# Second-layer routing logits from the transposed normalised rows, square-root factors, shared combine, attention shifted by one group

## The edit

The second layer's routing logits are computed from the transposed normalised rows `xT`, with gamma folded into the gate's weights (`gate1`), beta folded into the bias, and the second factor `rstd2` applied to the logits; the second set of transposes goes. Each reciprocal root is a square root on ScalarE and a reciprocal on VectorE. In both combines ScalarE weights the second result and VectorE adds it. In layer two, `head_products` and what follows are issued a group early, products go into three PSUM banks by q, k and v, and the output of odd blocks goes to a fourth bank. `wqkv`, gamma and beta have buffers of their own and are loaded at the start.

```diff
+QKV = 2
+EXPS = 7
...
+        gate1 = sb("gate1", [P, NE])
+        gbc = sb("gbc", [P, 2])
+        wqkv = sb("wqkv", [P, 3 * D])
+        gb = sb("gb", [P, 2, D])
...
+        q_of, v_of = (work[:, 0, :], work[:, 7, :]), (work[:, 2, :], work[:, 6, :])
...
+        def po_of(l, b):
+
+            return pb[:, 3, 0:D] if l == 1 and b % 2 else po[:, 0:D]
...
+            small += [(gbc[:, 0:1], a["gamma"].rearrange("o d -> d o")), (gbc[:, 1:2], a["beta"].rearrange("o d -> d o"))]
...
+            for dst, src in ((wqkv[:, :], a["wqkv"]), (gb[:, 0, :], a["gamma"].to_broadcast([P, D])),
+                             (gb[:, 1, :], a["beta"].to_broadcast([P, D]))):
+                e.dma_start(dst, src).then_inc(s_late, 16)
...
-                st.seq(e.activation(ntmp[:, :], vare[:, :], ACT.Ln))
-                e.activation(rstd[:, :], ntmp[:, :], ACT.Exp, scale=-0.5).then_inc(s_rstd, 1)
+                e.activation(rstd[:, :], vare[:, :], ACT.Sqrt).then_inc(s_rstd, 1)
+
+            def weight(l, g):
+
+                q = g % BACK
+                e.wait_ge(s_topw, l + 1)
+                e.wait_ge(s_back[q], g // BACK * 32 + (32 + l * (32 * GROUPS // BACK)))
+                for t in range(TG):
+                    at = results(l, 2 * q + 1)[:, t * D:(t + 1) * D]
+                    ins = e.activation(at, at, ACT.Identity, scale=topw[:, 1, col(g * TG + t)])
+                ins.then_inc(s_scl, 1)
...
+                e.copy(res[:, b % RR, :], po_of(l, b)).then_inc(s_res, 1)
...
+            e.wait_ge(s_const, 1)
+            st.seq(e.activation(table[:, :], idf[0:1, 0:1], ACT.Sqrt))
+            for g in range(GROUPS):
+                weight(0, g)
...
-            st.seq(e.activation(tmp2, var2, ACT.Ln))
-            e.activation(rstd2, tmp2, ACT.Exp, scale=-0.5).then_inc(s_rstd, 1)
+            e.activation(rstd2, var2, ACT.Sqrt).then_inc(s_rstd, 1)
...
-            for pair in range(0, GROUPS // 2):
-                for par in range(2):
-                    g = pair * 2 + par
-                    rows_high(1, g)
-                    e.wait_ge(s_xnT, g + (2 * GROUPS + 1))
-                    e.wait_ge(s_lg, g + (GROUPS - 1))
-                    e.copy(xfT(par), turned(par)).then_inc(s_xT, 1)
+            for g in range(GROUPS):
+                rows_high(1, g)
             gate_exp(2)
-
-            def head_input(g):
-                e.wait_ge(s_qkv, g + 1)
-                e.copy(xTg, xT[:, group(g)]).then_inc(s_xg, 1)
 
             def v_out(g):
                 e.wait_ge(s_qkv, g + 2)
-                e.copy(work[:, 2, :].rearrange("p (t c h) -> p t c h", t=TG, c=HD),
-                       pb[:, :, 2 * D:3 * D].rearrange("p t (h c) -> p t c h", c=HD)).then_inc(s_v, 1)
+                if g >= 2:
+                    e.wait_ge(s_tran, g)
+                e.copy(v_of[g % 2].rearrange("p (t c h) -> p t c h", t=TG, c=HD),
+                       pb[:, 2, :].rearrange("p (t h c) -> p t c h", t=TG, c=HD)).then_inc(s_v, 1)
 
             def head_exps(g):
-                for k in range(2):
+                for k, at in enumerate((q_of[g % 2], work[:, 1, :])):
                     e.wait_ge(s_qks, g * 2 + (k + 2))
-                    e.activation(work[:, k, :], work[:, k, :], ACT.Exp).then_inc(s_qke, 1)
+                    e.activation(at, at, ACT.Exp).then_inc(s_qke, 1)
 
             def head_group(g):
                 for i, tick in enumerate(ticks_of(1, g)):
                     blocks_tick(1, tick)
-                    if i == 0:
-                        head_input(g)
-                    if i == 2:
-                        v_out(g)
-                    if i == 4:
-                        head_exps(g)
-
+                    if g + 1 < GROUPS:
+                        if i == QKV + 1:
+                            v_out(g + 1)
+                        if i == EXPS:
+                            head_exps(g + 1)
+
+            e.wait_ge(s_topw, 2)
+            v_out(0)
+            head_exps(0)
             for g in range(GROUPS):
                 head_group(g)
             for tick in range(BLOCKS, BLOCKS + DRAIN):
                 blocks_tick(1, tick)
-            for g in range(0, GROUPS):
-                e.wait_ge(s_x1, g + (GROUPS + BACK + 1))
-                e.dma_start(out[bass.ds(g * GC, GC), :].rearrange("(t p) d -> p t d", p=P),
-                            x[:, bass.ds(g * TG, TG), :]).then_inc(s_out, 16)
+            for g in range(GROUPS + 2):
+                if g < GROUPS:
+                    weight(1, g)
+                if g >= 2:
+                    e.wait_ge(s_x1, g - 2 + (GROUPS + BACK + 1))
+                    e.dma_start(out[bass.ds((g - 2) * GC, GC), :].rearrange("(t p) d -> p t d", p=P),
+                                x[:, bass.ds((g - 2) * TG, TG), :]).then_inc(s_out, 16)
...
+            e.matmul(pb[:, 0, P:P + NE], gbc[:, 1:2].to_broadcast([P, P]), gate[:, 1, :], start=True, stop=True)\
+                .then_inc(s_b1T, 1)
...
-                    e.wait_ge(s_res, at)
-                o = po[:, 0:D]
+                    e.wait_ge(s_res, at - l)
+                o = po_of(l, b)
...
-            for g in range(GROUPS + 1):
-                if g < GROUPS:
-                    e.wait_ge(s_gb, g + 1)
-                    e.wait_ge(s_xT, g + (2 * GROUPS - 1))
-                    to_channels(big, g, turned(g % 2))
                 if g > 0:
-                    e.wait_ge(s_xT, g + 2 * GROUPS)
-                    gate_logits(1, g - 1, xfT((g - 1) % 2))
+                    e.wait_ge(s_xT, g + GROUPS)
+                    gate_logits(1, g - 1, xT)
+            e.wait_ge(s_xT, 2 * GROUPS)
+            gate_logits(1, GROUPS - 1, xT)
             ranks(1)
             e.wait_ge(s_slot, 2)
 
             e.wait_ge(s_late, 48)
 
             def head_products(g):
-                e.wait_ge(s_tran, g + 1)
-                e.wait_ge(s_xg, g + 1)
+                if g > 0:
+                    e.wait_ge(s_qks, 2 * g + 1)
+                    e.wait_ge(s_v, g + 1)
                 for t in range(TG):
-                    ins = e.matmul(pb[:, t, 0:3 * D], xTg[:, t * P:(t + 1) * P], wqkv[:, :], start=True, stop=True)
+                    for k in range(3):
+                        ins = e.matmul(pb[:, k, t * D:(t + 1) * D], xT[:, tile(g, t)], wqkv[:, k * D:(k + 1) * D],
+                                       start=True, stop=True)
                 ins.then_inc(s_qkv, 1)
 
             def head_group(g, expert):
                 for i, tick in enumerate(ticks_of(1, g)):
                     blocks_tick(1, tick, expert)
-                    if i == 1:
-                        head_products(g)
+                    if i == QKV and g + 1 < GROUPS:
+                        head_products(g + 1)
 
             for c in range(CHUNKS):
                 invert(1, c)
+                if c == 1:
+                    head_products(0)
...
+                st.seq(e.reciprocal(rstd[:, :], rstd[:, :]))
...
-                for k in range(2):
-                    for t in range(TG):
-                        at = x_all[:, tile(g, t)]
-                        ins = e.scalar_tensor_tensor(out=at, in0=results(l, 2 * q + k)[:, t * D:(t + 1) * D],
-                                                     scalar=topw[:, k, col(g * TG + t)], in1=at,
-                                                     op0=ALU.mult, op1=ALU.add)
-                    if k == 0:
-                        st.seq(ins)
-                ins.then_inc(s_x1, 1)
+                for t in range(TG):
+                    at = x_all[:, tile(g, t)]
+                    ins = e.scalar_tensor_tensor(out=at, in0=results(l, 2 * q)[:, t * D:(t + 1) * D],
+                                                 scalar=topw[:, 0, col(g * TG + t)], in1=at,
+                                                 op0=ALU.mult, op1=ALU.add)
+                st.seq(ins)
+                e.wait_ge(s_scl, l * GROUPS + g + 1)
+                e.tensor_tensor(x_all[:, group(g)], x_all[:, group(g)], results(l, 2 * q + 1), ALU.add)\
+                    .then_inc(s_x1, 1)
...
+            e.tensor_tensor(bgate[:, :], bgate[:, :], pb[:, 0, P:P + NE], ALU.add)
+            e.tensor_scalar(gate1[:, :], gate[:, 1, :], gbc[:, 0:1], None, ALU.mult).then_inc(s_b1p, 1)
...
+            st.seq(e.reciprocal(rstd2, rstd2))
...
+                                   rstd2.unsqueeze(2).to_broadcast([P, TILES, NE]), ALU.mult))
+            st.seq(e.tensor_tensor(logits[:, :, :], logits[:, :, :],
                                    bgate[:, :].unsqueeze(1).to_broadcast([P, TILES, NE]), ALU.add))
...
+            def head_shift(g):
+
+                psq = pb[:, 0, :].rearrange("p (c d) -> p c d", d=HD)
+                psk = pb[:, 1, :].rearrange("p (t h d) -> p t d h", t=TG, d=HD)
+                e.wait_ge(s_qkv, g + 2)
+                e.tensor_reduce(qmax, psq, AX_X, ALU.max)
+                st.seq(e.tensor_reduce(kmax.rearrange("p (t d) -> p t d", t=TG), psk, AX_X, ALU.max))
```

(120 more changed lines are left out.)

## What the kernel has to compute

```python
x = L0_attn_x
xn = _layernorm(x)
x = x + _L0_attn_ref(xn, ...) + _L0_ffn_ref(xn, ...)     # selective scan, 16 states; experts
xn = _layernorm(x)
x = x + _L1_attn_ref(xn, ...) + _L1_ffn_ref(xn, ...)

def _L1_attn_ref(x, W_Q, W_K, W_V):                      # 16 heads of 8, no product over the sequence
    Q, K, V = ((x @ W.T).reshape(B, L, 16, 8) for W in (W_Q, W_K, W_V))
    tran_V = einsum('bldh,blhe->blde', softmax(swapaxes(K, -1, -2)), V)
    return einsum('blhd,blde->blhe', softmax(Q), tran_V).reshape(B, L, d)

def _L1_ffn_ref(x, gamma, beta, Wg, bg, W1, b1, W2, b2):
    xf = (x - mean) / sqrt(var + 1e-5) * gamma + beta
    probs = softmax(xf @ Wg.T + bg)
    w = best two of probs, divided by their sum
    y = einsum('tef,edf->ted', gelu(einsum('tef', xf, W1) + b1), W2) + b2
    return x + sum over experts of y * w
```

## Where the time went without the edit

| | |
|---|---|
| time, median of 3 runs | 883.29 us |
| the profiled execution, time | 883.24 us |
| its span | 881.2 us |
| TensorE, VectorE, ScalarE, GpSimd busy | 640.6, 689.7, 420.3, 566.7 us |
| granted clock 530 to 630 us; 650 to 850 us | 0.50; 1.00 of full speed |
| VectorE add of a 512-token group into `x` (L1361) | 692 ns |
| TensorE pass, 128 x 128, f32 (L840, layer-two blocks) | 286 ns mean |

### One profiled run, no edit

How to read it: one execution, slowest core, us unless ns; L and a number is a source line. 1 busy time by engine, 2 the same in 40 slices (tenths; PEclk the granted TensorE clock), 3 DMA queues, 4 the chain that set the end, 5 groups by cost and what they waited for, 6 DMA issues and landing times.

```text
span 881.2 us, 15596 instructions
## 1 busy us (share of the span) xinstructions
PE 640.6 (73%) x4469; PEld 425.9 (48%) x4469; DVE 689.7 (78%) x1413; ACT 420.3 (48%) x692; POOL 566.7 (64%) x554
## 2 busy tenths in 40 slices
PE   0888126689999999999999502823489999999950
PEld 0333012236666566666566301722367777677740
DVE  4789899988776767767666486878289999999988
ACT  2566542329676557667652106600165554565520
POOL 1244257679988888888888602615557777877630
PEclk9855557779999999999999955555599999999985
DMA  6412422344444444434444260200111111111118
GB/s 181 166 51 66 131 73 83 90 108 134 123 121 121 120 116 122 119 117 118 119 106 115 71 181 1 72 25 1 31 34 41 44 44 41 44 46 44 39 47 253
DMA packets 68923, 78.40 MB, mean 89 GB/s; under 512 B 10608, under 2 KB 43862, under 8 KB 68848
## 3 DMA queue, kind: packets, MB, share of 16 engines
q1 hardware_dynamic: 55408, 57.46, 22.8%
q0 software_dynamic: 9216, 17.85, 7.5%
q10 hardware_dynamic: 4224, 2.10, 0.8%
HBM read 62.43 MB, written 15.99 MB: 89 GB/s over the span
## 4 chain that ended last, share of the span: by engine, by line
DVE 41%; POOL 21%; PE 16%; issue 12%; ACT 6%; DMA 2%; SPq 2%; POOLq 0%; DVEq 0%; ACTq 0%
POOL work L497 10%; POOL xrow L477 5%; DVE work L1333 4%; DVE work L1348 4%; DVE decay L1332 4%; DVE decay L1355 4%; POOL results L483 4%; DVE x L1098 4%; DVE work L1194 3%; PE po L840 2%; PE pb L795 2%; DVE arena L994 2%; POOL arena L287 2%; PE po L745 2%; ACT work L666 1%
## 5 line engine op out<-in xcount | busy, mean ns | idle before, releaser
L483 POOL DMA_INDIRECT results<-res,pair_of x144 | 157.3, 1092 | 58.9 <-issue 37.4
L477 POOL DMA_INDIRECT xrow<-rows,row_of x144 | 156.6, 1087 | 41.9 <-issue 29.3
L1194 DVE TENSOR_TENSOR_SCAN work<-decay,pb 128x512 f32<-128x512 f32 x128 | 155.1, 1212 | 17.5 <-PE pb L795 16.3
L840 PE MATMUL po<-w2f,arena 128*128 x1152 | 164.6, 286 | 0.1
L795 PE MATMUL pb<-work,idf 128*128 128x512 f32 x256 | 144.0, 651 | 13.6 <-POOL work L497 11.0
L619 ACT ACTIVATE arena<-ph 128x512 f32<-128x512 f32 x144 | 86.1, 598 | 118.3 <-PE ph L826 117.4
L840 PEld LDWEIGHTS po<-w2f,arena 128*128 128x128 f32 x1152 | 139.5, 191 | 3.5 <-issue 0.7
L824 PE MATMUL ph<-xrT,w1h 128*128 128x128 f16 x576 | 113.7, 222 | 0.1
L826 PE MATMUL ph<-xrT,w1l 128*128 128x128 f16 x576 | 112.7, 219 | 0.0
L825 PE MATMUL ph<-xrT,w1h 128*128 128x128 f16 x576 | 112.4, 219 | 0.0
L603 ACT ACTIVATE decay<-big,avec 128x510 f32<-128x510 f32 x128 | 83.0, 710 | 47.8 <-DVE work L1194 47.6
(11 more groups left out here) (207 smaller groups left out, 1176.1 us busy)
## 6 DMA issues: line engine op xcount, KB each, us to landing
work<-c_rows SPq DMA_DIRECT2D x64, 256.0 KB, 3.3
c_ring<-c_rows SPq DMA_DIRECT2D x64, 256.0 KB, 3.3
decay<-in_w SPq DMA_DIRECT2D x16, 256.0 KB, 3.0
w2f<-in_w SPq DMA_DIRECT2D x8, 512.0 KB, 6.7
rows<-rows SPq DMA_DIRECT2D x16, 256.0 KB, 2.2
decay<-results SPq DMA_DIRECT2D x16, 256.0 KB, 3.9
big<-results SPq DMA_DIRECT2D x16, 256.0 KB, 4.8
xrow<-rows,row_of POOLq DMA_INDIRECT x144, 3.2
```

Of the source, the lines that this page charges most:

```text
L477: e.indirect_dma_start(xrow[:, b % XR, :], None, rows_dram[l], bass.IndirectOffsetOnAxis(row_of[:, b:b + 1], 0)).then_inc(s_row[b % XR], 16)
L483: e.indirect_dma_start(res_dram[l], bass.IndirectOffsetOnAxis(pair_of[:, b:b + 1], 0), res[:, b % RR, :], None, bounds_check=NRES - 1, oob ...
L840: ins = e.matmul(o, hid_f[:, b % FR, c * P:(c + 1) * P], w2f[:, bass.ds(en * HID + (l * NE * HID + c * D), D)], start=False, stop=(c == HC ...
L1194: e.tensor_tensor_scan(product_row(at), decay[:, n, :], pb[:, at % 3, :], 0.0, ALU.mult, ALU.add).then_inc(s_scan, 1)
```

## On the chip

The kernel now needs 3.3% less time.

The changed kernel takes 855.77 us (median of 8 runs, 852.34 to 857.45); the kernel before took 884.82 us in its 8 runs (882.12 to 887.15). The ratio is 0.967, with a 95% interval of 0.9651 to 0.969: 29 us less, where 24 us were forecast. The profiled execution took 851.53 us, its span is 849.5 us.

A forecast was written before the change was run, and what follows sets the result against it. The prediction took TensorE to be almost always at work in the block loop and VectorE to become the bound before the logits; 3 + 2.5 + 1 + 11.5 + 3 + 3 = 24 us gave about 859 us, between 849 and 869.

The forecast's parts named there:

- Logits: Second layer's logits: transposes leave the path, VectorE's scale and shift (24.1 us) end at about 566 us and bound; gain 11.5 us.
- First combine: Combine after layer one: one whole-group add replaces four weighted adds, ScalarE weights; 0.4 us for each of 8 groups, 3 us.
- Block loop: Layer two's blocks: second accumulator frees TensorE of 8.4 us of waiting, narrower products cost something; net 3 us.
- the price of the narrow products: Block loop: splitting the products into 128-wide ones costs an estimated 0.5 us a group.
- the way to a slower kernel: Block loop: 24 narrow passes cost 0.29 us each without overlap, seven groups lose 29 us, time 888 us; chance of slower 0.03.
- First block: Wait for layer two's first block: first products, 5.13 us ahead of it at half clock, move into the inversion; 3 us counted.
- what was feared: First block: with the products moved into the inversion, the clock may rise later into the blocks; gain therefore counted as 3 us.
- Last stretch: Last combine: same whole-group add with ScalarE weighting, but transfers follow closely; perhaps 2.5 us gained.
- The start: Start of the kernel: one square root replaces a logarithm, a table load and an exponential; saves about 1 us.

## Review

### Why the prediction was right, and where its terms were off

The main cause is the wait for the second layer's logits: from the end of the second statistics to the first operation on the logits the kernel before took 43.9 us and the changed one 31.5 us, 12.4 of the 28.8 us gained behind the scan of layer one. With the second set of transposes put back alone, that stretch was 40.4 us, 8.9 us of the 12.4, and the ratio to the kernel before 0.9777 in place of 0.967, or 9.4 us on 883 us. The forecast was 859 us (849 to 869) and the time 855.8 us. Its terms, one by one:

- **Logits, 11.5 us forecast, 12.4 us measured.** The step was that the transposes leave the path and VectorE's scale and shift become the bound. Both held: scale and shift took 24.1 us in both kernels and now end right where the logits begin. They bound by VectorE's order alone, for TensorE's products for the logits were ready 6.1 us earlier; whether taking the logits ahead of the last groups' scale and shift gains anything was not tried. TensorE had needed 21.7 us for transposes and logits behind ScalarE's last normalised group, in the run with the transposes put back. The roots gave less here than their table loads suggest: with logarithm and exponential put back alone, the factor came 3.1 us later, this stretch grew by 1.15 us and the routing behind it by 2.1 us. The additional multiplication, which the forecast had in this term, costs 0.45 us in the next stretch.
- **First combine, 3 us forecast, 6.4 us measured.** The weighting on ScalarE gave what was forecast: with both combines back on VectorE alone this stretch grew by 3.3 us. The sum missed the loads of `wqkv`, gamma and beta, which had stood in the queue ahead of the combine's first transfers: with them put back there, VectorE waited 7.20 us for its first results and not 4.05 us. The diff showed the move, and the prediction gave it no price.
- **Block loop, 3 us forecast, 5.8 us measured.** The mechanism, a second accumulator that frees TensorE of a wait, was right, and without it nothing is gained: with one accumulator put back alone the blocks took 215.51 us, no less than in the kernel before (214.72 us), against 208.89 us. It is not the whole gain: with the old order of the attention and the second accumulator they took 211.21 us, 3.5 us less than before, and the early order gave the other 2.3 us. Mis-sized was the price of the narrow products, estimated at 0.5 us a group: 24 passes of 128 columns took 2.84 us where 8 of 384 had taken 2.75 us. That also ends the way to a slower kernel, in which each narrow pass would have cost 0.29 us of its own. The forecast's own numbers, 8.4 us of waiting less 0.5 us for each of seven groups, give 4.9 us, not the 3 us put down.
- **What bounded the loop.** The prediction named TensorE alone. VectorE was as near: its attention took 26.92 us a group before, 0.70 us of it waiting for ScalarE's exponentials. With the attention put back into its own group, and the second accumulator kept, that wait returned and the blocks took 211.21 us. So two engines stood within a few per cent of each other, each held up by ScalarE; the early order shortens the loop only once the accumulator is free. In the changed kernel VectorE needs 26.13 us a group and waits for nothing there, and TensorE is busy for 26.3 of 27 us.
- **First block, 3 us forecast, 1.5 us measured.** The stretch from the last index to the first block became 3.8 us shorter, but the routing and inversion ahead of it 2.3 us longer. The products moved into the inversion held up the matmuls that GpSimd's and VectorE's next rows wait for: with the products back in front of the first block, the stretch of routing and inversion was 1.9 us shorter and the next one 2.1 us longer, so moving them gained only 0.2 us up to the first block. The other 1.7 us of that last stretch are gained with the products in front of the first block too (10.57 us against 12.28 us); there the kernel before let TensorE wait 1.28 us for ScalarE's copy of their input, which the change drops, but the copy was not put back alone. The prediction took the inversion for a free place and gave no price for it. The clock did what was feared, with a turn that the forecast had not: the moved products lifted it to full at about 585.6 us, but TensorE then stood idle from 587.8 us, and its next matmuls, at 592.7 us, had half clock again. It rose for good at about 616.4 us (0.58 on average from 613 to 617 us), 3.0 us past the first block's first matmul, where before it had risen at about 636 us, at the end of the products, as these windows show (width, busy us of five engines, granted clock, DMA share, GB/s; the kernel before, then the changed one):

```profile
630.00:634.00 4.00, 2.72 (x5) 1.52 (x5) 0.00 (x0) 1.10 (x2) 3.00 (x4) 0.50 0.19 50
634.00:638.00 4.00, 4.00 (x30) 2.58 (x29) 0.00 (x0) 1.23 (x2) 2.87 (x4) 0.75 0.23 52
```

```profile
580.00:590.00 10.00, 6.56 (x72) 6.43 (x72) 7.55 (x43) 0.00 (x0) 3.03 (x7) 0.72 0.01 2
590.00:600.00 10.00, 2.94 (x44) 2.60 (x45) 5.74 (x32) 0.00 (x0) 6.44 (x12) 0.62 0.00 0
...
609.00:613.00 4.00, 1.11 (x8) 0.70 (x8) 3.90 (x7) 0.59 (x1) 3.09 (x4) 0.50 0.21 49
613.00:617.00 4.00, 3.69 (x26) 3.44 (x26) 3.93 (x4) 2.46 (x3) 3.39 (x3) 0.58 0.21 53
617.00:621.00 4.00, 4.00 (x48) 3.53 (x47) 3.90 (x5) 1.50 (x4) 3.09 (x4) 1.00 0.23 49
```

- **Last stretch, 2.5 us forecast, 2.7 us measured**; with the combines back on VectorE alone it grew by 2.8 us.
- **The start, 1 us forecast, nothing measured.** VectorE has the first factor of layer one at 20.9 us before and 21.1 us after. One table load is saved, but ScalarE first waits for all small inputs, and the change adds two to them (the wait at the head of ScalarE's list, before and after):

```profile
ACT avec L520 <- DMA b_raw<-in_b: 14.5, 1, 14.5
```

```profile
ACT avec L524 <- DMA gbc<-in_beta: 15.9, 1, 15.9
```

So the total came close because the largest term was right in mechanism and size. That the rest of the error stayed small was in part luck: what the forecast missed on the good side, the loads (3.2 us) and the loop (2.8 us) above all, was partly cancelled by the first block (1.5 us) and the start (1 us). The interval of the ratio is 3.4 us wide on 883 us; the effect of the loads is read from the traces and is not separate in the times.

### What to carry to other kernels

Read a stretch by its last arriver: 21.7 us of transposes and logits mattered because the engine's order put them behind the first pass, and once they are gone the bound is the next engine's 24.1 us. Then ask whether that bound is one of data or, as here, only of the engine's own order. Price every line of a diff that moves a transfer or a product, also the ones that look like housekeeping: three loads ahead of a waited-for transfer in its queue delayed it here by 3.15 us, of which their issue was 1.3 us. In a loop where two engines are within a few per cent of each other, the gains do not add: here the second accumulator alone gave 3.5 us, the early order alone nothing, and both together 5.8 us.

### What the runs showed of the hardware

Two VectorE operations on two inputs of 128x256 took 1.26 us each beside GpSimd's subtractions and 0.43 us without them, so work saved ahead of such a place can be given back there. The Trainium skill, page "SBUF — State Buffer", section "Who interferes with whom", says that a VectorE instruction with two SBUF inputs contends with a GpSimd instruction that reads SBUF, that the shared ports are an exclusive lock, and that the order of issue decides which of the two is blocked; the trace agrees, as the two 1.26 us operations start 0.2 and 0.28 us behind a GpSimd operation of 1.18 and 1.25 us and end 0.3 us after it, while the one between them took 0.41 us.

A switch of ScalarE's table cost 1.30 us in the kernel before: the load that starts at 541.86 us lasts 1.28 us, and the logarithm starts at 543.16 us. The Trainium skill, page "ScalarE: Activation LUTs", section "What ACT_TABLE_LOAD costs", gives about 1283 ns for the load, which the trace shows too, and about 1380 ns of draining besides, which does not appear in this chain.
